# State-space stage of a graph network: six GpSimd products with an added neighbour in place of eight single products

### Which function is being tuned?

```python
dA = jnp.exp(dt[:, :, None] * A[None])
dBu = dt[:, :, None] * B[:, None, :] * u[:, :, None]
def step(hst, inp):
    dAt, dBut, Ct = inp
    hst = dAt * hst + dBut
    return (hst, hst @ Ct)          # sum over the 16 states
_, ys = lax.scan(step, jnp.zeros((D_INNER, D_STATE), h.dtype), (dA, dBu, C))
y = (ys + u * D_skip) * jax.nn.silu(z)
return y @ w_out
```

### Which lines change?

GpSimd's units become 2, 7 and 12 of each half (six in a chunk) where they were every fourth (eight). After its product GpSimd waits for VectorE's product of the unit before and adds that tile onto its own; TensorE leaves the unit before out and counts two slots free when it has added the sum. VectorE multiplies 26 units. The DMA of C for GpSimd is released by the product rather than by `pool_p`.

```diff
-POOL_AT = tuple(range(1, UN, 4))
+POOL_AT = tuple(16 * h + n for h in range(2) for n in (2, 7, 12))
...
-        pool_p, cbc_in = sem("pool_p"), [sem(f"cbc_in{k}") for k in range(2)]
+        pool_p, cbc_used, cbc_in = sem("pool_p"), sem("cbc_used"), [sem(f"cbc_in{k}") for k in range(2)]
...
-                        sp.wait_ge(pool_p, c * NPOOL + (at + P0 - 1))
+                        if at >= 2 or has_back(c):
+                            sp.wait_ge(cbc_used, c * NPOOL + (at - 1))
...
-                pool.tensor_tensor(ps[:, u % RG, :], hs[:, u % RG, :], cbc[:, at % 2, :], ALU.mult).then_inc(pool_p, 1)
+                pool.tensor_tensor(ps[:, u % RG, :], hs[:, u % RG, :], cbc[:, at % 2, :], ALU.mult).then_inc(cbc_used, 1)
+                pool.wait_ge(cbc_used, c * NPOOL + (at + 1))
+                pool.wait_ge(p_ready, c * ND + (vector_units(u) + V0))
+                pool.tensor_tensor(ps[:, u % RG, :], ps[:, u % RG, :], ps[:, (u - 1) % RG, :], ALU.add).then_inc(pool_p, 1)
...
                 n, h = u % ST, u // ST
+                if u + 1 in POOL_AT:
+                    return
...
-                pe.matmul(y_bank, m.ident[:, :], ps[:, u % RG, :], start=(n == 0), stop=(n == ST - 1)).then_inc(p_used, 1)
+                pe.matmul(y_bank, m.ident[:, :], ps[:, u % RG, :], start=(n == 0), stop=(n == ST - 1)).then_inc(p_used, 2 if u in POOL_AT else 1)
```

### What did one profiled run look like?

How to read it: one execution, slowest core, us unless ns; L and a number is a source line. 1 busy time by engine, 2 the same in 40 slices (tenths; PEclk the granted TensorE clock), 3 DMA queues, 4 the chain that set the end, 5 groups by cost and what they waited for, 6 DMA issues and landing times. The chain is left out here.

```text
span 1586.5 us, 21138 instructions
## 1 busy us (share of the span) xinstructions
PE 1135.4 (72%) x5556; PEld 646.3 (41%) x5556; DVE 1192.9 (75%) x1956; ACT 775.1 (49%) x1205; POOL 692.6 (44%) x530
## 2 busy tenths in 40 slices
PE   1355555554446889999899989999887732099995
PEld 0244333433332333444344434444333332088885
DVE  4889999999984278898889888888999846713332
ACT  4745455555544546565555646464664243213333
POOL 0011221121121387787878777877889523300000
PEclk9978888888887999999999999999998956599998
DMA  6588888888843365655556555656455200055551
GB/s 215 204 316 321 315 328 318 321 319 321 319 179 107 116 202 168 195 179 184 178 173 179 181 176 170 203 163 211 136 169 164 88 1 1 6 183 162 162 166 50
DMA packets 109340, 299.46 MB, mean 189 GB/s; under 512 B 13176, under 2 KB 13824, under 8 KB 96320
## 3 DMA queue, kind: packets, MB, share of 16 engines
q1 hardware_dynamic: 93440, 269.99, 51.3%
q10 hardware_dynamic: 15840, 28.84, 4.7%
HBM read 269.29 MB, written 29.49 MB: 188 GB/s over the span
## 5 line engine op out<-in xcount | busy, mean ns | idle before, releaser
L759 POOL TENSOR_TENSOR bx_fast<-dtu_fast,bbc_fast 128x512 f32<-128x512 f32 x320 | 417.7, 1334 | 1.9 <-POOL dtu_fast L744 1.0
L949 DVE TENSOR_TENSOR_SCAN hs_fast<-ps,state_fast,bx_fast 128x512 f32<-128x512 f32 x320 | 399.5, 1269 | 10.6 <-issue 6.3
L351 PE MATMUL ps<-h_halves,masked 128*128 128x257 f16 x1600 | 219.5, 298 | 217.1 <-DVE masked L293 217.1
L1123 PE MATMUL ps<-agg,ident 128*128 128x512 f32 x640 | 332.7, 609 | 3.8 <-DVE yg_fast L965 3.8
L910 ACT ACTIVATE ps<-dts_fast,decay_fast 128x512 f32<-128x512 f32 x320 | 217.4, 688 | 222.4 <-DVE hs_fast L949 220.9
L351 PEld LDWEIGHTS ps<-h_halves,masked 128*128 128x128 fp8e4 x1600 | 163.4, 106 | 273.5 <-issue 240.8
L258 ACT ACTIVATE sign_out<-adj 128x2048 bf16<-128x2048 uint32 x100 | 191.0, 1910 | 143.9 <-DVE bits L303 143.2
L471 PE MATMUL ps<-h_halves,bits_l 128*128 128x257 f16 x1600 | 179.0, 275 | 67.1 <-DMA bits_l<-adj_compact 67.1
L1053 PE MATMUL ps<-bits_fast,h_halves 128*128 128x512 fp8e4 x800 | 208.6, 385 | 25.0 <-DVE h_halves L152 24.6
L471 PEld LDWEIGHTS ps<-h_halves,bits_l 128*128 128x128 fp8e4 x1600 | 157.0, 98 | 89.0 <-issue 67.3
L311 DVE TENSOR_SCALAR same_label<-label_now,label_col 128x512 fp8e4<-128x512 bf16 x400 | 190.1, 535 | 0.0
(11 more groups left out here) (269 smaller groups left out, 1172.3 us busy)
## 6 DMA issues: line engine op xcount, KB each, us to landing
adj<-in_adj SPq DMA_DIRECT2D x100, 1024.0 KB, 7.0
bbc_fast<-bc_rows SPq DMA_DIRECT2D x320, 256.0 KB, 3.6
adj_compact<-bits ACTq DMA_DIRECT2D x100, 256.0 KB, 6.2
bits_fast<-adj_compact SPq DMA_DIRECT2D x80, 320.0 KB, 3.9
bits_l<-adj_compact SPq DMA_DIRECT2D x40, 640.0 KB, 4.0
cbc_fast<-bc_rows SPq DMA_DIRECT2D x80, 256.0 KB, 3.3
x_cur<-in_x SPq DMA_DIRECT2D x1, 2560.0 KB, 10.6
h_block<-in_L_gnn_h SPq DMA_DIRECT2D x10, 256.0 KB, 7.1
```

Of the source, the lines that this page charges most:

```text
L351: mm = pe.matmul(m.acc[it // 2][:, it % 2, 0:HW], masked[:, k % MR, at:at + P], m.hh[:, k * CH + j, 0:HW], start=(k + j == 0), stop=(k == ...
L759: pool.tensor_tensor(bx[:, u % RG, :], dtu[:, q, u // ST, :], bbc[:, u % 4, :], ALU.mult).then_inc(bx_ready, 1)
L949: dve.tensor_tensor_scan(hs[:, u % RG, :], da_bank[u % 3], bx[:, u % RG, :], state[:, u:u + 1], ALU.mult, ALU.add).then_inc(scan_done, 1)
L1123: pe.matmul(y_bank, m.ident[:, :], ps[:, u % RG, :], start=(n == 0), stop=(n == ST - 1)).then_inc(p_used, 1)
```

### What were the times without the change?

| | |
|---|---|
| measured, median of 3 | 1589.75 us |
| the profiled execution's own time | 1590.58 us |
| its span in the trace | 1586.5 us |
| PE (TensorE) busy | 1135.4 us, 72% |
| DVE (VectorE) busy | 1192.9 us, 75% |
| ACT (ScalarE) busy | 775.1 us, 49% |
| POOL (GpSimd) busy | 692.6 us, 44% |
| L1123, TensorE adds `ps` | 640 matmuls, 332.7 us |
| L751, GpSimd products | 80, 101.8 us |
| L957, VectorE products | 240, 159.1 us |
| L1112, TensorE spreads C | 240, 94.3 us |

### What did the forecast say?

TensorE was taken to bound chunks 0 to 7 and VectorE the last two: 34 us gained, about 4 us given back, sum -30 us, about 1559 us, 8 times in 10 between 1544 and 1579.

### Faster or slower?

Slower: a run takes 3.0% more time than it did.

The changed kernel took 1638.64 us (median of 4 runs, 1635.35 to 1640.17) against 1589.51 us: ratio 1.0304, 95% interval 1.0286 to 1.0322, so 49 us slower, where 30 us faster had been forecast.

What follows compares the result with a forecast made beforehand.

Steps and rivals of the forecast that it cites:

- TensorE bounds chunks 0 to 7: State-space stage beside the adjacency product: TensorE, net 5.4 us a chunk lighter, is the limit; gain 4.3 us a chunk, 34 us.
- Two more products on VectorE: Each chunk: VectorE gets two more products, 1.3 us, and then works about 63 us a chunk.
- GpSimd's 5.1 us more a chunk: Twelve GpSimd operations for eight at 1.27 us each; its idle time ahead of its products, 61.4 us in 300, takes them up.
- The sum has about six units of room: GpSimd's sum has about six units before TensorE wants it, so it should rarely be waited for.
- The last two chunks: Without the adjacency product VectorE bounds them; extra products, and GpSimd as possible new limit, give back about 4 us.
- The rival named in the forecast: GpSimd, in order, delays dBu; late scans, TensorE waits: chunks 74 us or more, last two 65, about 1602 us; slower 0.08.

### Why was the forecast wrong?

**The main cause.** The change made GpSimd do a product and an addition ahead of a small operation that VectorE waits for: the scaling for the next chunk's layer norm. GpSimd works through its program in order. With the units that it multiplies at 2, 7 and 12 the product of unit 7 stood in front of the scaling, could start only when VectorE's scan of unit 7 had ended, and with the addition and one dBu (the scan's input, which GpSimd makes for every unit) delayed the scaling until 2.88 us after VectorE was ready for it (the chunk at 813 us). Over the stage VectorE waited 30.3 us for it in nine waits, where the kernel before has one wait of 4.0 us. With this one operation issued ahead of the product the changed kernel took 1589.3 us, as the kernel before (ratio 0.9997), in place of 1638.6; and a hold-up alone, put into the kernel before at the same place (a wait for the scan of unit 7 and two idle multiplications), made it 1627.8 us against 1590.0 (ratio 1.0227). So the 49 us are the order of GpSimd's work, not its amount. Of the 2.88 us the addition accounts for about 1.4 us (an estimate from its 1.27 us and the 0.16 us of idle time before it), and the rest is the late product; the late product without its addition, with the scaling still behind it, was not run. The forecast gain of 30 us is missing beside this, for the reasons of the first two steps below.

**What the stall cost beyond the wait.** Two things add to the 30.3 us. The normalize itself took longer; source view, before and then after (duration in ns: shortest, median, longest):

```profile
L986 DVE SCALAR_TENSOR_TENSOR soft_fast<-soft_fast,lin_fast x10: 677/678/1667, 519.8 to 1154.3; 128x512 f32<-128x512 f32 x10
```
```profile
L990 DVE SCALAR_TENSOR_TENSOR soft_fast<-soft_fast,lin_fast x10: 693/1732/1734, 521.6 to 1201.9; 128x512 f32<-128x512 f32 x10
```

Its median is 1.73 us where it was 0.68: it was released together with GpSimd's next dBu. It reads two SBUF operands, and so does the dBu. By the Trainium skill, page "SBUF — State Buffer", section "SBUF: two separate sides", VectorE with two SBUF inputs and a GpSimd operation that reads SBUF lock a shared port pair for a whole instruction, and the loser waits. The trace agrees: the dBu began at 812.88 us and one takes 1.27 us, the normalize ran from 812.96 for 1.73 us, and where GpSimd was idle, in the kernel before at 718.34 us, it took 0.68. The one time that the normalize was held up in the kernel before, at 569.54 us, it took 1.67 us too. And TensorE, left without work, lost its clock. Windows view of the changed kernel, 4 us stretches, TensorE's busy time (first column behind the length) and the granted clock (third from the end):

```profile
808.00:812.00 4.00, 2.41 (x8) 0.76 (x6) 2.08 (x3) 1.25 (x3) 3.84 (x4) 1.00 0.00 0
812.00:816.00 4.00, 0.00 (x0) 0.00 (x0) 3.04 (x3) 0.08 (x1) 4.00 (x4) 0.74 0.32 104
816.00:820.00 4.00, 3.48 (x7) 1.42 (x8) 4.00 (x6) 2.78 (x5) 2.27 (x2) 0.50 0.42 149
820.00:824.00 4.00, 4.00 (x10) 1.87 (x9) 4.00 (x5) 0.98 (x3) 2.56 (x3) 0.90 0.62 222
824.00:828.00 4.00, 4.00 (x13) 1.74 (x12) 2.66 (x5) 2.48 (x4) 4.00 (x4) 1.00 0.26 91
```

After 6.12 us without a matmul the array ran at its lower level, 1.2 GHz (0.50), until it had been busy again for some us; a pair of sums took 1.91 us for 1.02. The Trainium skill, page "TensorE: Matmul & The Clock Gate", section "HAM oscillation — how this bites in real kernels", tells of the same pattern with a wait for a DMA: a wait between groups of matmuls, then work at the low clock. Here the wait is for VectorE, and the trace agrees. How much of the 49 us is the wait, how much the longer normalize and how much the clock was not separated. With the scaling ahead the wait is 2.5 us in the stage, once; the other two recover in part, the normalize to a median of 1.03 us and the clock between 600 and 1100 us from 0.92 to 0.96, where the kernel before had 0.99.

**Step by step.**

- TensorE bounds chunks 0 to 7, so that 5.4 us less work for it bring 4.3 us a chunk: wrong. Busy 47.9 of 50 us at full clock did not make TensorE the one limit. With six of 32 sums left out and nothing else changed the kernel took 1564.1 us against 1588.6; that is 24.5 us, or 3.1 us for each of the eight chunks if all of it falls there, for 6.2 us of TensorE's work removed. VectorE and TensorE pass work back and forth at each unit: between 600 and 1200 us VectorE's waits for TensorE went from 60.5 to 45.1 us in that run, and TensorE's for VectorE's products from 33.9 to 55.0 us.
- Two more products on VectorE are 1.3 us that the chunk has room for: wrong. With GpSimd cut to six products, 26 on VectorE, all 32 sums and the scaling ahead, the kernel took 1613.2 us against 1589.6: 23.6 us, with the two spreadings of C that go with the products. VectorE's busy share of 84% left out its waits for TensorE, and these grew as well, from 60.5 to 78.1 us between 600 and 1200 us. These two steps cancel: 24.5 us saved, 23.6 given back, and the six pairs of product and addition without the hold-up are worth nothing, as measured. One part of this stays open: with 26 products on VectorE, 26 sums and no additions TensorE's clock was 0.95 between 600 and 1100 us, with 24 products and 26 sums 1.00, and what that cost was not separated.
- GpSimd's 5.1 us more a chunk fit into its idle time: right for the amount, wrong for the place, and this is the step behind the 49 us. With the scaling ahead, leaving the six additions out changed nothing (1589.9 us without them, 1589.3 us with them). What the step missed is that idle time ahead of a late product is not free for what stands behind that product.
- The sum has about six units of room before TensorE wants it: right; TensorE's waits in the changed kernel list none for GpSimd's sum. But TensorE is not GpSimd's only consumer, and the other one was not looked at.
- The last two chunks give back about 4 us: near in size. From VectorE's first gate of chunk 7 to that of chunk 9 it is 126.5 us in the kernel before, 132.5 in the changed kernel and 128.4 with the scaling ahead.
- The rival named in the forecast, GpSimd in order holding work up (1602 us), had the right kind of mechanism and the wrong victim: dBu came late only once (3.9 us), the scaling in nine waits.

### What carries over to other kernels?

When work is added to or moved on an engine that runs in order, list every operation behind the new place with its consumer and its deadline, the small ones too, and put the urgent ones ahead of any operation that must wait for a late input. Two engines that exchange tiles at each step can be bounded by their round trip: price a relief of the busier one by how much of the other's waits for it can go (here 15.4 of 60.5 us in 600 us), not by its busy time, and count each operation added to the other one in full at least (here 13 us of products, with the spreadings that go with them, cost 23.6 us).

### What was not expected of the hardware?

An operation that starts together with its releaser's next instruction can be lengthened by it, and the release itself lines the two up: VectorE's normalize began 0.08 us after GpSimd's next dBu (812.96 and 812.88 us) and took 1.73 us for 0.68, and it took 1.66 us or more in nine of ten chunks. And TensorE's clock did not follow its busy share from kernel to kernel: in 100 us stretches from 600 to 1100 us, with six sums left out of the kernel before, it was busy 88 to 94% and stayed at 1.00, while in the changed kernel with the scaling ahead, busy 87 to 93%, it was granted 0.93 to 0.98. Why was not found.
